# First experts of a two-layer transformer: the bias folded into centred first weights

### Which function is being tuned?

```python
x = _layernorm(x + attention(x))             # every row of x now sums to zero (up to rounding)
logits = xf @ w_router                       # xf: 2048 x 128
probs = softmax(logits); topk_w, topk_idx = top_k(probs, 2)
h = jnp.einsum('te,ieh->tih', xf, w1) + b1   # 8 experts, 128 -> 512
h = gelu(h)
out = jnp.einsum('tih,ihe->tie', h, w2) + b2 # 512 -> 128
x = _layernorm(x + jnp.sum(out * weights[..., None], axis=1))
```

### Which lines change?

Rows of x sum to zero, so coordinate 0 is minus the sum of the others, and x·W equals the sum over i > 0 of x_i (W_i − W_0). The first weights are loaded with the bias in row 0, and VectorE subtracts a broadcast copy of row 0 (`first`) from rows 1 to 127 (the scalar is 0 on partition 0 and −1 elsewhere). Coordinate 0 of the stored rows is set to one while they are stored, and put back afterwards, so that row 0 of the weights adds the bias. The bias matmul of `up` goes; the one of `down` stays, now with a table of 128 columns instead of 640, and takes over the wait for the selector. The rows are stored at once, after the transposes for the router, instead of in two halves. The second weights are loaded after the centring.

```diff
@@ Experts0Weights
+        self.first = at("first", [P, N0, F0], self.W1)
     def sync(self, sp):
-        sp.dma_start(self.raw1[:, :, :], io["w1_0"]).then_inc(self.s_raw, 16)
-        sp.dma_start(self.raw2[:, :, :, :], io["w2_0"]).then_inc(self.s_raw2, 16)
+        for half in range(2):
+            of = slice(half * N0 // 2, (half + 1) * N0 // 2)
+            sp.dma_start(self.raw1[1:P, of, :], io["w1_0"][1:P, of, :]).then_inc(self.s_raw[half], 16)
+            sp.dma_start(self.raw1[0:1, of, :], io["bias0"][of, 0:F0].rearrange("(o n) f -> o n f", o=1)).then_inc(self.s_raw[half], 16)
+            sp.dma_start(self.first[:, of, :], io["w1_0"][0:1, of, :].to_broadcast([P, N0 // 2, F0])).then_inc(self.s_raw[half], 16)
+
+    def second(self, sp):
+        sp.wait_ge(self.s_centred, N0)
+        sp.dma_start(self.raw2[:, :, :, :], self.chip.io["w2_0"]).then_inc(self.s_raw2, 16)
+
+    def vector(self, dve, e):
+        if e % (N0 // 2) == 0:
+            dve.wait_ge(self.s_raw[e // (N0 // 2)], 48)
+        self.chip.nc.vector.scalar_tensor_tensor(out=self.raw1[:, e, :], in0=self.first[:, e, :], scalar=self.chip.const[:, CONST_NPREV + 1:CONST_NPREV + 2],
+                                                 in1=self.raw1[:, e, :], op0=ALU.mult, op1=ALU.add).then_inc(self.s_centred, 1)
     def scalar(self, act, e):
-        if e == 0:
-            act.wait_ge(self.s_raw, 16)
+        act.wait_ge(self.s_centred, e + 1)
@@ first attention, VectorE
+                    elif what == "scores" and g == NG0 - 1 and n % G0 == G0 - 1 and n // G0 - EXPERTS_AT + 1 in range(N0):
+                        experts.vector(dve, n // G0 - EXPERTS_AT + 1)
@@ first experts, SyncE
-                sp.dma_start(stored[:, 0:EARLY, :], chip.x[:, 0:EARLY, :]).then_inc(s_stored, 16)
-                sp.wait_ge(s_x, T - EARLY - POOLED)
-                sp.wait_ge(s_x_pool, POOLED)
-                sp.dma_start(stored[:, EARLY:T, :], chip.x[:, EARLY:T, :]).then_inc(s_stored, 16)
+                sp.wait_ge(s_first, 2)
+                sp.dma_start(stored, chip.x[:, :, :]).then_inc(s_stored, 16)
@@ first experts, GpSimd
-                pool.wait_ge(s_stored, 32)
+                pool.wait_ge(s_xT_ps, NC)
+                nc.gpsimd.tensor_copy(x_first[:, :], chip.x[:, :, 0]).then_inc(s_first, 1)
+                pool.wait_ge(s_first, 1)
+                nc.gpsimd.memset(chip.x[:, :, 0:1], 1.0).then_inc(s_first, 1)
+                pool.wait_ge(s_stored, 16)
                 pool.wait_ge(s_found, SOURCE)
                 for n in range(NG):
                     gather(n)
+                nc.gpsimd.tensor_copy(chip.x[:, :, 0], x_first[:, :]).then_inc(s_first, 1)
@@ first experts, TensorE: up
-                    pe.wait_ge(s_which, n + 1)
-                    nc.tensor.matmul(h, which[:, n % NOB, :], b_tab[:, 0:F0], start=True, stop=False)
-                    nc.tensor.matmul(h, xT_hi[:, b, :], hi, start=False, stop=False)
+                    nc.tensor.matmul(h, xT_hi[:, b, :], hi, start=True, stop=False)
@@ first experts, TensorE: down
-                    nc.tensor.matmul(o[:, 0:E], which[:, n % NOB, :], b_tab[:, F0:F0 + E], start=True, stop=False, skip_group_check=True)
+                    pe.wait_ge(s_which, n + 1)
+                    nc.tensor.matmul(o[:, 0:E], which[:, n % NOB, :], b_tab[:, :], start=True, stop=False, skip_group_check=True)
```

More of the change, by code:

```diff
@@ L189, in __init__ @@
         sb = lambda name, shape: chip.ctx.enter_context(nc.sbuf_tensor("f0_" + name, shape, F32))
-        self.route, self.bias, self.router = sb("route", [P, ROUTE_PAD]), sb("bias", [P, F0 + E]), sb("w_router", [P, N0])
+        self.route, self.bias, self.router = sb("route", [P, ROUTE_PAD]), sb("bias", [P, E]), sb("w_router", [P, N0])
         self.chip, base = chip, -(-nc.sbuf_base // 32) * 32
@@ L201, in __init__ @@
         self.s_small = chip.sem("f0_small")
-        self.s_raw, self.s_raw2 = chip.sem("f0_raw1"), chip.sem("f0_raw2")
+        self.s_raw, self.s_raw2, self.s_centred = [chip.sem(f"f0_raw1_{half}") for half in range(2)], chip.sem("f0_raw2"), chip.sem("f0_centred")
         self.s_hi, self.s_lo = chip.sem("f0_w1_hi"), chip.sem("f0_w1_lo")
@@ L207, in small @@
         sp.dma_start(self.route[:, :], io["route0"][:, :ROUTE_PAD]).then_inc(self.s_small, 16)
-        sp.dma_start(self.bias[:, :], io["bias0"]).then_inc(self.s_small, 16)
+        sp.dma_start(self.bias[:, :], io["bias0"][:, F0:F0 + E]).then_inc(self.s_small, 16)
         sp.dma_start(self.router[:, :], io["router0"]).then_inc(self.s_small, 16)
@@ L412, in _ @@
                 experts.sync(sp)
+                experts.second(sp)
             @block.gpsimd
@@ L870, in layer0_experts @@
         route, b_raw, router_w = experts.route, experts.bias, experts.router
-        b_hi, b_tab = sb("b_hi", [P, F0 + E], F32R), sb("b_tab", [P, F0 + E], F32R)
+        b_hi, b_tab = sb("b_hi", [P, E], F32R), sb("b_tab", [P, E], F32R)
+        x_first = sb("x_first", [P, T])
         upper, ones, zeros = sb("upper", [P, P], BF16), sb("ones", [P, P], BF16), sb("zeros", [P, N0 * PAIRS0])
@@ L899, in layer0_experts @@
         s_std, s_rstd, s_x, s_x_pool, s_xT_ps, s_xT = sem("std"), sem("rstd"), sem("x"), sem("x_pool"), sem("rowsT_ps"), sem("rowsT")
-        s_stored, s_const_dma = sem("stored"), sem("const_dma")
+        s_stored, s_first, s_const_dma = sem("stored"), sem("x_first"), sem("const_dma")
         s_logits, s_less, s_exp = sem("logits"), sem("less"), sem("exp")
@@ L1049, in _ @@
                 pe.wait_ge(experts.s_lo, N0)
-                pe.wait_ge(s_bias, 2)
                 expert = {}
@@ L1060, in _ @@
                     if n == 2:
+                        pe.wait_ge(s_bias, 2)
                         pe.wait_ge(s_w2_lo, N0)
@@ L1290, in _ @@
                         mark(n + 2)
+                dve.wait_ge(s_first, 3)
                 for c in range(NC):
```

### What did one profiled run look like?

How to read it: one execution, slowest core, us unless ns; L and a number is a source line. 1 busy time by engine, 2 the same in 40 slices (tenths; PEclk the granted TensorE clock), 3 DMA queues, 4 the chain that set the end, 5 groups by cost and what they waited for, 6 DMA issues and landing times. The chain is left out here.

```text
span 745.7 us, 11028 instructions; the slowest of 8 cores (719.2 to 745.7 us)
## 1 busy us (share of the span) xinstructions
PE 613.7 (82%) x3464; PEld 420.7 (56%) x3464; DVE 425.6 (57%) x1270; ACT 346.7 (46%) x755; POOL 283.4 (38%) x326
## 2 busy tenths in 40 slices
PE   4695999989999986518888987546999999999796
PEld 1464656646666643506777876525555555556585
DVE  5069757966889953686333443377576655222323
ACT  2643568657756668653333433256222222233642
POOL 6000222322334349115546554200334565664351
PEclk9868899999999999558989899856899999999898
DMA  4202000200110330511111115318100000000000
GB/s 98 56 4 54 1 1 1 58 1 2 23 36 1 122 131 0 136 40 33 40 34 43 37 40 33 100 35 301 67 1 0 1 0 2 0 1 1 0 1 7
DMA packets 19930, 28.69 MB, mean 38 GB/s; under 512 B 2370, under 2 KB 14148, under 8 KB 19108
## 3 DMA queue, kind: packets, MB, share of 16 engines
q1 hardware_dynamic: 17380, 22.89, 10.8%
q0 software_dynamic: 2496, 5.12, 3.4%
HBM read 20.07 MB, written 3.74 MB: 32 GB/s over the span
## 5 line engine op out<-in xcount | busy, mean ns | idle before, releaser
L651 DVE CUSTOM_DVE_ANT_0 ps<-ps,const 128x384 f32<-128x384 f32 (+1 forms) x256 | 133.5, 563 | 33.3 <-PE ps L492 32.5
L600 ACT ACTIVATE a_probs<-ps 128x384 f32<-128x384 f32 (+1 forms) x256 | 110.4, 484 | 67.2 <-PE ps L510 66.1
L1544 POOL TENSOR_TENSOR a_total<-a_total,a_probs 128x512 f32<-128x512 f32 (+1 forms) x64 | 77.4, 1209 | 60.1 <-ACT a_probs L1674 59.6
L510 PE MATMUL ps<-a_q_st,a_k_own 128*128 128x384 f32 (+1 forms) x256 | 93.9, 388 | 5.1 <-DVE a_row_max L651 5.0
L1674 ACT ACTIVATE a_probs<-ps 128x512 f32<-128x512 f32 x72 | 41.3, 574 | 121.3 <-PE ps L1608 95.4
L492 PE MATMUL ps<-a_k_own,a_q_st 128*128 128x384 f32 (+1 forms) x256 | 88.9, 369 | 9.5 <-DMA a_k_own<-a_k_st 4.8
L431 POOL TENSOR_SCALAR_AFFINE_SELECT a_probs<-a_probs 128x512 f32<-128x512 f32 x60 | 40.1, 668 | 129.6 <-ACT a_probs L600 129.6
L1621 PE MATMUL ps<-a_probs,x 128*128 128x512 f32 (+1 forms) x144 | 70.6, 574 | 0.0
L510 PEld LDWEIGHTS ps<-a_q_st,a_k_own 128*128 128x128 f32 x256 | 47.9, 192 | 38.8 <-ACT a_probs L600 25.8
L1706 DVE TENSOR_REDUCE a_row_max<-ps 128x1 f32<-128x512 f32 (+3 forms) x80 | 47.5, 607 | 37.2 <-PE ps L1584 24.0
L435 POOL TENSOR_SCALAR_AFFINE_SELECT a_probs<-a_probs 128x512 f32<-128x512 f32 x60 | 38.6, 643 | 70.6 <-ACT a_probs L600 70.6
(11 more groups left out here) (299 smaller groups left out, 1298.0 us busy)
## 6 DMA issues: line engine op xcount, KB each, us to landing
f_w<-in_ffn SPq DMA_DIRECT2D x2, 3328.0 KB, 19.6
a_k_own<-a_k_st SPq DMA_DIRECT2D x16, 256.0 KB, 4.4
f_raw<-in_w SPq DMA_DIRECT2D x2, 2048.0 KB, 14.3
f_rows<-z_rows SPq DMA_DIRECT2D x8, 256.0 KB, 5.3
x<-in_x SPq DMA_DIRECT2D x4, 256.0 KB, 7.2
x_rows<-x SPq DMA_DIRECT2D x2, 512.0 KB, 4.0
f_x_in<-x_rows,f_source POOLq DMA_INDIRECT x39
z_rows<-f_out,f_target POOLq DMA_INDIRECT x39
```

What stands on the lines that cost most here:

```text
L510: nc.tensor.matmul(ps[:, score_bank(u), (lo - kb + 1) * P:(hi_t - kb + 2) * P], k_own[:, b, a, kb * P:(kb + 1) * P], q_st[:, g % QB0, lo * ...
L600: nc.scalar.activation(probs[:, (g * T + kb) % PB0, a, cols], ps[:, score_bank(u), cols], ACT.Exp, scale=SCALE0).then_inc(s_exp, 1)
L651: nc.vector.tensor_tensor_reduce(out=sc, in0=sc, in1=chip.const[:, CONST_MASK + (lo - t + 1) * P:CONST_MASK + (hi_t - t + 2) * P], scale=1 ...
L1544: nc.gpsimd.tensor_tensor(sums, sums, probs[:, u % NPB, lo:], ALU.add).then_inc(s_total, 1)
```

### What were the times without the change?

| what | before |
|---|---|
| time, median of 3 runs | 746.95 us (746.69 to 747.16) |
| the profiled execution's own time | 747.48 us |
| its span on the slowest core (core 3) | 745.7 us |
| spans of cores 0 to 3 | 741.7 to 745.7 us |
| spans of cores 4 to 7 | 719.2 to 722.5 us |
| TensorE busy in the span (matmuls) | 613.7 us, 82% |
| VectorE, ScalarE, GpSimd busy | 425.6, 346.7, 283.4 us |
| first and last bias matmul of `up` (L1017) | 338.5 and 468.4 us |
| TensorE busy, 360 to 470 us; granted clock | 92.78 of 110 us; 0.91 of full speed |

### Did it help?

Run time went up by 7.5%.

The changed kernel takes 803.16 us (median of 4 runs, 799.89 to 806.0) against 747.06 us: a ratio of 1.0748, with a 95% interval from 1.0701 to 1.0796. It is 7.5% slower.

The account below looks back on a forecast made before the run. TensorE was taken to pace the experts' stage where it runs smoothly; of 9 to 11 us saved there, about 8 of the 10 us would be kept, with 0.5 us loss allowed, giving 739.3 us, from 735 to 745.

Parts of the forecast that it names:

- what is added is mostly hidden: In the attention: eight VectorE operations of about 0.69 us, later second weights and store, mostly hidden; 0.5 us loss allowed.
- Its slot is worth 0.23 to 0.29 us a tile, over 39 tiles 9 to 11 us, all of it on TensorE's order: Experts' stage, 338.5 to about 475 us: removing the bias matmul shortens TensorE's pace of 2.51 us a tile.
- Not all of it will be kept: Experts' stage: GpSimd's two transfers, about 2.5 us a tile, match TensorE's pace; about 8 of the 10 us kept.
- The late load of the second weights and the late store: Weights load near 291 us, wanted at 312.8 us; the store starts later, but gathers wait until 333 us.
- strongest way to slower: GpSimd takes the whole gain, centring delays ScalarE's exponentials by 1 to 2 us: 748.5 us; slower overall had 0.09.

### Why was the prediction wrong?

The prediction was 739.3 us, 735 to 745, with slower at 0.09; the kernel takes 803.16 us, 7.5% more than before.

**The step that failed first: "what is added is mostly hidden".** It priced the new vector operations and the order of the loads, and took for granted that the first weights would come in as fast as before. They do not. The main cause of the 7.5% is the load of rows 1 to 127 in place of all 128: a transfer of 127 partitions ran at 26 to 29 GB/s and a share of 0.06 to 0.09 of the sixteen DMA engines, as one engine would (0.0625), where the loads of 128 partitions ran at 255 GB/s. The two halves hold 2 x 1016 KB, which at 26.5 GB/s is 2 x 39 us from 252 us on, to about 330 us. The high parts were wanted from 273.4 us on; they began at 299.5 us, and the second half's centring at 341.5 us, 11 us past that sum (the bias rows and broadcast copies came over the same queue; what the 11 us are was not looked into). ScalarE stood 59.2 us waiting for the centred weights, with the attention's exponentials behind them, and the first scatter of results came 56.3 us late. Put alone into the kernel before, this load made it 8.2 to 10.0% slower (four executions of 806 to 822 us); with all 128 rows loaded and the bias written over row 0 afterwards, the whole change was only 0.34% slower (0.06 to 0.62%). No run separates the count of 127 from the start at row 1. The Trainium skill's page "DMA: Bandwidth & Descriptors" (section "Why a DMA increments its semaphore by 16 and not by 1") has a rule by the count: a transfer is split over the largest number of engines, up to sixteen, that divides the outer dimension of both its sides, and it names 127 partitions as a case that gets one. The traces agree with that: a share of 0.06 to 0.07 while little else was loaded.

**"Its slot is worth 0.23 to 0.29 us a tile, over 39 tiles 9 to 11 us, all of it on TensorE's order."** This is the bias matmul that was taken off TensorE. Its slot was measured about rightly, its place on the path was not. The stage of the experts, from the first scatter to the last, took 126.5 us instead of 126.9 on the slowest core. Three things stood behind the bias matmul. The first is TensorE's sequencer, which issues its instructions and loads the tile's expert into a register before the tile's first matmuls (`up`). Its instructions by line, in the changed kernel (ns, min/median/max):

```profile
L1073 PEldq TENSOR_LOAD <-f_owner x39: 297/303/492, 394.1 to 523.7; - x39
L1073 PEldq FUSED_REGOPS  x39: 28/151/172, 394.6 to 524.1; - x39
```

```profile
L1058 PEldq FUSED_REGOPS  x156: 46/55/60, 401.9 to 528.5; - x156
```

The eleven matmuls of a tile that have the register in their address take one step of the sequencer each, about 0.13 us from one to the next. From 457.01 to 459.65 us its records follow each other with gaps of at most 0.11 us, and that is 2.64 us: the tile's pace in a smooth stretch. In the kernel before the matmuls needed 2.51 us, so the sequencer was at most a little ahead; with the bias matmul gone it no longer got ahead. On the slowest core the next tile's first matmul started at most 0.53 us after the start of a tile's last group of matmuls in 20 of 36 tiles before, and in 6 of 36 after.

With each tile's expert fixed in the program, so that no register is read, the fold did shorten the median tile from 2.51 to 2.29 us on the cores of the die that ends earlier, which is about the slot that was forecast. But that die's stage became only 2.8 us shorter (100.4 to 97.6 us), and there the second thing shows: GpSimd's two transfers take 2.50 us a tile, more than the 2.29 us. The third is the die that sets the time: its cores need 16 to 23 us more for this stage than the others', and there even the fold without registers gave 1.1 us (116.1 to 115.0), while two kernels without the fold differ by 4 us. Without registers the kernels with and without the fold both ended at a ratio of 0.9932 to the kernel before. The cause of that die's stalls stays open.

**"Not all of it will be kept", because of GpSimd's 2.5 us a tile.** This was half right. In the changed kernel GpSimd waited 49.1 us for results on the slowest core, in 22 of its 39 scatters (49.2 us and 21 before), so it did not set the pace throughout. But with the register gone as well, it took most of the gain on the die that ends earlier: its scatters there start 2.50 to 2.57 us apart, about 30 times in 38, and TensorE waits 8.3 to 9.4 us for gathered rows. No run made GpSimd faster, so this is read from the traces alone.

**The added work itself.** The late load of the second weights and the late store were hidden as forecast. With all 128 rows loaded, the second weights were issued at 294.9 us, landed 10.0 us later and were first read at 315.4 us; the store was issued at 314.5 us and landed 5.8 us later, and the gathers began at 336.0 us, behind a wait of 21.5 us for the routing (`f_owner`). The centring was priced at 0.69 us an operation and 0.5 us of loss in all; in that kernel it took 1.1 us by its median and made ScalarE wait 3.4 us on the slowest core, and the experts' first weight matmul came at 340.3 us instead of 338.4 (means of eight cores). The "strongest way to slower", in which GpSimd takes the whole gain of the stage and 1 to 2 us of such waits are added (748.5 us), is close in its number to what the change does once its load is put right (ratio 1.0034); what took the gain there, by the traces, was the sequencer and the late die more than GpSimd. The actual way to 803 us was not among those considered.

### What carries over to other kernels?

Before a load is cut, look at how many partitions are left: leaving one row of 128 out cost 56 us here, and the cure was to load all rows and overwrite the one. A matmul that is taken off TensorE pays only if the rest of the chain can go faster too: where addresses come from registers, compare the sequencer's steps per tile (2.64 us here) with the matmuls' slots (2.29 us), and then the next engine's work per tile (GpSimd's 2.50 us), before counting a slot as a gain. Where one die is always later in a stage, read the gain from that die's cores.

### What did the runs show of the hardware that was not expected?

- A transfer of 127 partitions moved 26 to 30 GB/s where 128 partitions moved 215 to 255, and held the queue's next issue for 18 to 39 us.
- Reading a register on TensorE (0.30 us, and 0.15 us behind it) and 0.13 us a matmul with a register in its address made a sequencer pace of 2.64 us for a tile whose 17 matmuls TensorE executes in 2.29 us.
- With each tile's expert fixed instead of read from a register, the kernel before became 0.68% faster (0.41 to 0.96%), and the change with all 128 rows loaded went from 0.34% slower than the kernel before to 0.68% faster, although no arithmetic was removed.
- In the experts' stage the cores of one die, not always the same one, took 16 to 23 us longer than the others. ScalarE and VectorE stood idle there for 28 to 65 us a core in waits for which the trace names nothing on that core; on the other die it lists no such wait.
- The granted clock fell to 0.50, the lower of TensorE's two levels, while it waited for the load, and on core 3 was 0.69 in the first 16 us of the tiles that followed (394 to 410 us) against 0.87 in the like stretch before (338 to 354 us).
